# Graph layer, edge stage: local numbers spread over the partitions by TensorE instead of by a broadcasting DMA

## The chip, the cores and the metric

One core of one Trainium2 chip runs the whole layer in one launch. The metric is the device time of the launch in microseconds: the median of the runs. The kernel before takes 3270.97 us, the median of 3 runs between 3269.44 and 3274.89 us.

## The reference, cut to what matters

The layer normalises x (6250 nodes, 512 features), adds a graph attention over 100000 edges sorted by target node and a linear attention, and then a mixture of experts. The change lies in the graph attention alone, which computes, for 8 heads of 64 features:

```
e = el[src] + er[dst]                      # one score per edge and head
e = where(e >= 0, e, 0.2 * e)
exp_e = exp(e - segment_max(e, dst)[dst])
a = exp_e / segment_sum(exp_e, dst)[dst]
rst = segment_sum(feat_v[src] * a, dst)    # 512 features per node
```

The changed part prepares `er[dst]`, the target's half of the score, for every edge.

## The kernel before, in words

Nodes lie in 49 tiles of 128. Edges lie in steps of 128 edges, each step belonging to one node tile; there are 832 steps, worked in 52 chunks of U = 16 steps. The instruction order on every engine is written out by hand, and semaphores with counted values tie the engines together. `chunks` peels the first two and the last chunks, and loops over the rest two at a time.

For each step of a chunk c:

- GpSimd gathers the 128 rows `v_table[src]` (values of 512 features and 8 scores, 2080 bytes a row) by an indirect DMA (`values`, L637) into `vg`, which holds two chunks. The gathers for steps i and i+1 of a chunk wait until TensorE has done steps i and i+1 of the chunk two before (`step_mm`), because they overwrite its rows.
- VectorE multiplies the rows by their weights (`step`, L1192), and builds for four steps at a time the 0/1 matrix of local target numbers (`found`, L1198). Its signal `step_pv` lets TensorE take steps; TensorE waits for one step ahead of its own.
- TensorE adds the products into the two accumulating banks of the current node tile (`step`, `half`, L1575). When a step ends a tile, it closes the banks (L1565), waits until ScalarE has copied the sums (`snapshot`, L776), and opens them again. There are 49 such closings.

Woven into the steps of chunk c is the preparation of the chunk after it: the scores (`scored`, after VectorE's step 5), their running maximum (`run_max`, step 7), the link over the chunk's 32 ends (`linked`, step 9), the joined maximum (`joined_max`, step 11) and the shift (`shifted`, step 13), after which ScalarE takes the exponentials (`weights`, L764, its step 8). TensorE does small products between them: `turned_e` after its step 1 (L1545), `gathered_ends` after 3, `spread_ends` after 5, `turned_max` after 8 and `factors` after 13. Each engine works its list in order, so an early wait holds all that is behind it.

For the chunk two ahead `er[dst]` is prepared. A chunk has 16 x 128 local target numbers (0 to 127, bf16, 4 KB). `chunk_in` (L753, a DMA that ScalarE issues after its step 8) reads them from `local_table` and writes them to all 128 partitions, 512 KB in all. After its step 4 VectorE compares all 2048 columns with the partition's number (`turned_hot`, L1134) and gets `hot_t`, the transposed 0/1 matrices. TensorE multiplies them in four groups with the tile's scores (`expanded`, printed as L1397 with 24 columns, after steps 6, 10 and 14 and at the end of the chunk) into the bank `spread`; the last group of chunk c+1 signals `er_mm`, for which `turned_hot(c + 2)` waits. ScalarE lays the tile's scores out (`tile_scores`, L767) for these groups, one between every two snapshots. `scored` then sums `spread` (L1138) and, when all 16 gathers of its chunk have landed, adds the source's half (L1140).

Of the kernel before, what the change touches and what calls it, by code (L numbers as in the profile page):

```python
# [11 lines left out]
BF16 = mybir.dt.bfloat16  # L12
ALU = mybir.AluOpType
# [4 lines left out]
P = 128  # L18
N, D, E = 6250, 512, 100000
# [6 lines left out]
U = 16  # L26
# [3 lines left out]
NCH = ST // U  # L30
# [15 lines left out]
SPARE = 8  # L46
ROWS = X * CAP + SPARE * P
HALF = D // 2 + H // 2
DUMMY, ACC, PREP = 0, 2, 4
BETWEEN = (6, 10, 14)  # L50
FIRST = 64
CHUNK_TOP = FIRST * 2 ** U - 1
# [7 lines left out]
    "dummy_set", "e_gelu", "e_hhi", "e_hmm", "e_ht", "e_htp", "e_lin", "e_out", "e_sub", "e_tp", "e_xhi",  # L60
    "e_xt", "e_ymm", "ends_in", "ends_out", "er_mm", "er_set", "er_split", "ev_tp", "experts_in", "fac_in",
    "fl_mm", "fold_mm", "fold_out", "fold_v", "g_in", "g_mm", "g_out", "g_zero", "hot_t", "jn_den", "jn_m",
    "jn_x", "lg_mm", "lg_tp", "lg_xt", "lk_done", "lk_mm", "local_out", "m_in", "m_tp", "mx_b", "mx_mm",
    "mx_n1", "mx_n2", "mx_norm", "mx_out", "mx_q0", "mx_q1", "mx_q2", "mx_q3", "mx_qn", "mx_st0", "mx_st1",
    "mx_st2", "mx_st3", "p_exp", "p_row", "p_set", "pj_kexp", "pj_kf", "pj_kmin", "pj_ks", "pj_kv", "pj_q",
    "pj_qf", "pj_st0", "pj_st1", "pj_tp", "pj_tt", "pj_v", "pj_vout", "pj_x0", "pj_x1", "pj_x2", "pj_x3",
# [78 lines left out]
def wait_past(eng, sem, t, lag):  # L145

    if not isinstance(t, int) or t >= lag:
        eng.wait_ge(sem, t + (1 - lag))
# [7 lines left out]
def later(t, lag):  # L156

    return not isinstance(t, int) or t >= lag


def gps_layer(nc, x, src_rows, dst_rows, dst_last, w_src, b_src, w_dst, b_dst, w_val, b_val, attn_l,
# [3 lines left out]
    local_table = nc.dram_tensor("local_table", (TB * P, P), BF16, kind="Internal").ap()  # L165
# [11 lines left out]
    with ExitStack() as ctx:  # L177
# [15 lines left out]
        p_no = sb("p_no", [P, 1])  # L193
# [53 lines left out]
        def at(off, *shape, dt=None):  # L247
            n = int(np.prod(shape))
            assert off + n <= ARENA, (off, shape)
            v = arena[:, off:off + n]  # L250
            if dt is not None:
                v = v.bitcast(dt)
            if len(shape) == 2:
                v = v.rearrange("p (a b) -> p a b", a=shape[0])
            elif len(shape) == 3:
                v = v.rearrange("p (a b c) -> p a b c", a=shape[0], b=shape[1])
            return v
# [4 lines left out]
        o = 4 * KC * D + 4 * D + KC * 4 * H  # L262
# [15 lines left out]
        o = 26448  # L278
# [11 lines left out]
        o = -(-b_end // 8) * 8  # L290
# [16 lines left out]
        o = 26448  # L307
# [4 lines left out]
        o = a_end  # L312
# [7 lines left out]
        o = b_end  # L320
# [8 lines left out]
        o = 0  # L329
# [2 lines left out]
        fin = at(o, 2 * D + DH); o += 2 * D + DH  # L332
        er_cur = at(o, U * 3 * H // 2, dt=BF16); o += U * 3 * H // 2
        hot_t = at(o, U * P // 2, dt=BF16); o += U * P // 2
        locals_ = at(o, U * P, dt=BF16).rearrange("p (b n) -> p b n", b=2); o += U * P
        pen = at(o, 2, P + 1); o += 2 * (P + 1)
        assert o <= 26448, o
        o = b_end
# [12 lines left out]
        lg_xt = at(xt_at, 2, D)  # L351
        o = rows_at
# [4 lines left out]
        o = rows_at  # L357
# [4 lines left out]
        o = 0  # L362
# [7 lines left out]
        ones_b = sb("ones_b", [P, P], BF16)  # L370
# [23 lines left out]
        ps = ctx.enter_context(nc.psum_tensor("ps", [P, 8 * D], F32))  # L394
        bank = [ps[:, i * D:(i + 1) * D] for i in range(8)]
        key_sum = [bank[3], bank[6]]
        prep, spread = bank[PREP], bank[7][:, 0:U * 3 * H]
        sems = {}

        def s(name):  # L400
            name = REUSED.get(name, (name, 0))[0]
            if name not in sems:
                sems[name] = sem(name)
            return sems[name]
# [287 lines left out]
        def _(act):  # L692
# [57 lines left out]


            def chunk_in(c, b):
                act.dma_start(locals_[:, b, :], local_table[bass.ds(c * U, U), :].rearrange("s e -> (s e)").unsqueeze(0)  # L753
                              .broadcast_to([P, U * P])).then_inc(s(f"chunk_in{b}"), 16)
                act.dma_start(pen[:, b, :], pen_table[bass.ds(c * U, U), :].unsqueeze(1).broadcast_to([U, H, P + 1]))\
                    .then_inc(s(f"chunk_in{b}"), 16)

# [115 lines left out]
        def _(dve):  # L873
# [26 lines left out]
            n = 0  # L900
# [20 lines left out]
            for i in range(2):  # L921
                half = slice(i * HS, (i + 1) * HS)
                dve.tensor_scalar(d128[:, half], bank[4 + i][:, 0:HS], float(P), None, ALU.mult)
                last = dve.tensor_tensor(k_row[:, half], s_io[:, half], bank[4 + i][:, 0:HS], ALU.subtract)
# [33 lines left out]
            for i in range(2):  # L958
                half = slice(i * HS, (i + 1) * HS)
                dve.tensor_copy(first_d[:, half], bank[i][0:H, 0:HS])  # L960
                last = dve.tensor_copy(last_d[:, half], bank[2 + i][0:H, 0:HS])
# [166 lines left out]
            def of_steps(col):  # L1128
                return col.unsqueeze(2).broadcast_to([P, U, 2])

            def turned_hot(c, b, r):
                dve.wait_ge(s(f"chunk_in{b}"), 32 * (r + 1))
                wait_past(dve, s("er_mm"), c, 1)
                dve.tensor_scalar(hot_t, locals_[:, b, :], p_no[:], None, ALU.is_equal).then_inc(s("hot_t"), 1)  # L1134

            def scored(c, b, r):
                dve.wait_ge(s("er_mm"), c + 1)
# [67 lines left out]
            def chunk(c, b, r, own):  # L1205
                more = not (isinstance(c, int) and c == NCH - 1)
                n, q = 1 - b, (r if b == 0 else r + 1)
                for i in range(U):
                    if i % V == 0:
                        found(c * U + i, i)  # L1210
                    if i == 0:
                        dve.wait_ge(s("p_exp"), c + 1)
                    step(i, b)
                    if i == 3 and later(c, 1):
                        factored(c)
                        rescaled(c)
                    if not more:
                        continue
                    if i == 4 and not (isinstance(c, int) and c == NCH - 2):
                        turned_hot(c + 2, b, r + 1)  # L1220
                    elif i == 5:
                        scored(c + 1, n, q)
                    elif i == 7:
                        run_max(c + 1, n)
                    elif i == 9:
                        linked(c + 1)
                    elif i == 11:
                        joined_max(c + 1, n)
                    elif i == 13:
                        shifted(c + 1, n)  # L1230
            dve.wait_ge(s("mx_out"), NT)
            dve.memset(halves(ps[:, DUMMY * D:(DUMMY + 2) * D], D)[:, :, 0:HALF], 0.0).then_inc(s("dummy_set"), 1)
            turned_hot(0, 0, 0)
            scored(0, 0, 0)
            run_max(0, 0)
            linked(0)
            joined_max(0, 0)
            shifted(0, 0)
            turned_hot(1, 1, 0)
            chunks(dve, chunk, lambda c, n: (None,) * n, 0)  # L1240

            def weights_lo(c):
# [149 lines left out]
        def _(pe):  # L1392
            def product(dst, pairs, opened=True, closed=True):

                n = len(pairs)
                for i, (a, b) in enumerate(pairs):
                    last = pe.matmul(dst, a, b, start=(opened and i == 0), stop=(closed and i == n - 1))  # L1397
                return last
# [132 lines left out]

            def expanded(c, g):
                if g == 0:
                    pe.wait_ge(s("hot_t"), c + 1)
                    wait_past(pe, s("e_lin"), c, 1)
                pe.wait_ge(s("er_set"), c * (U // V) + (g + 1))
                for i in range(g * V, g * V + V):
                    cols = slice(i * 3 * H, (i + 1) * 3 * H)
                    last = product(spread[:, cols], [(hot_t[:, i * P:(i + 1) * P], er_cur[:, cols])])
                if g == U // V - 1:  # L1540
                    last.then_inc(s("er_mm"), 1)

            def turned_e(c):
                pe.wait_ge(s("e_lin"), c + 1)
                pe.transpose(prep[:, 0:P], e_flat, ident[:]).then_inc(s("ev_tp"), 1)  # L1545
# [9 lines left out]
            def turned_max(c):  # L1555
                pe.wait_ge(s("m_in"), c + 1)
                pe.transpose(prep[:, 2 * P:3 * P], m_t, ident[:]).then_inc(s("m_tp"), 1)
# [35 lines left out]
            def chunk(c, b, r, own):  # L1593
                word = own[0][1]
                more = not (isinstance(c, int) and c == NCH - 1)
                ahead = not (isinstance(c, int) and c >= NCH - 2)
                if later(c, 1):
                    pe.wait_ge(s("rescaled"), c)
                    for h in range(2):
                        pe.matmul(sums[h], ident[:], acc_kept[:, h, :], start=True, stop=False)  # L1600
                for i in range(U):
                    step(c * U + i, i, b, word)
                    if not more:
                        continue
                    if i == 1:
                        turned_e(c + 1)
                    elif i == 3:
                        gathered_ends(c + 1)
                    elif i == 5:
                        spread_ends(c + 1)  # L1610
                    elif i == 8:
                        turned_max(c + 1)
                    elif i == 13:
                        factors(c + 1)
                    elif i in BETWEEN and ahead:
                        expanded(c + 2, BETWEEN.index(i))
                if more:
                    empty(False, True).then_inc(s("acc_shut"), 1)
                if ahead:
                    expanded(c + 2, U // V - 1)  # L1620
            pe.wait_ge(s("mx_out"), NT)
            pe.wait_ge(s("dummy_set"), 1)
            pe.wait_ge(s("er_split"), 5)
            for g in range(U // V):
                expanded(0, g)
            turned_e(0)
            gathered_ends(0)
            spread_ends(0)
            turned_max(0)
            for g in range(U // V):  # L1630
                expanded(1, g)
            empty(True, False).then_inc(s("tile_sum"), 1)
# [126 lines left out]
```

## Time and profile before

| | |
|---|---|
| median of 3 runs | 3270.97 us |
| the profiled execution, its own time | 3272.46 us |
| its span, first to last instruction | 3270.6 us |
| granted TensorE clock over the span | 0.83 |
| busy: TensorE / VectorE / ScalarE / GpSimd | 70% / 55% / 32% / 39% |
| edge stage | about 806 to 2238 us of the span |

In a row, a time is in microseconds unless it is marked otherwise, "x8" counts instructions, and brackets give how long the engine had been idle before the group and what ended that. L12 is line 12 of the kernel before. PE is TensorE, DVE is VectorE, ACT is ScalarE, POOL is GpSimd.

### The profile page before, as it was taken

What the parts mean: (1) busy time and instruction counts of PE and PEld (TensorE: products, weight loads), DVE (VectorE), ACT (ScalarE), POOL (GpSimd) and SP (SyncE); (2) the same over time, 40 slices, a digit from 0 to 9 for tenths busy, and PEclk for the clock granted to TensorE, in tenths of its full rate; (3) what the DMA queues carried; (4) which work ended last, traced back from release to release, by engine and by line L of the source; (5) the groups of instructions that cost most, each with busy time, mean ns of one, the idle gap of its engine ahead of it and who ended that gap; (6) DMA issues with size and microseconds to landing.
All of it is one profiled execution on the core that took longest, in us unless ns stands there. A gap on an engine that the chain in (4) does not pass through costs nothing. (4 is left out here: it accounts for less than half of the span.)

```text
span 3270.6 us, 50353 instructions
## 1 busy us (share of the span) xinstructions
PE 2297.1 (70%) x11245; PEld 1745.2 (53%) x11246; DVE 1812.1 (55%) x3898; ACT 1034.5 (32%) x2749; POOL 1284.2 (39%) x1406
## 2 busy tenths in 40 slices
PE   4999999665777778787877777874333349999300
PEld 3777777322555555555555555553333348888200
DVE  5444444587766766666666666663543324444333
ACT  0111111001444444444444444443533313333100
POOL 0000000300666666666666566550343342222344
PEclk9999999798888888888888889886555569999655
DMA  3121222654666666666666666654556534444576
GB/s 123 52 73 65 73 65 68 218 168 144 186 179 182 185 182 185 185 186 191 186 188 182 185 183 192 180 165 171 161 133 134 128 75 146 144 147 147 186 245 237
DMA packets 238376, 508.79 MB, mean 156 GB/s; under 512 B 50320, under 2 KB 76432, under 8 KB 238208
## 3 DMA queue, kind: packets, MB, share of 16 engines
q0 software_dynamic: 85936, 274.85, 28.4%
q1 hardware_dynamic: 134752, 196.94, 19.5%
q10 hardware_dynamic: 17520, 35.44, 3.4%
q14 instruction: 146, 1.20, 0.1%
q8 instruction: 22, 0.36, 0.1%
HBM read 394.73 MB, written 112.37 MB: 155 GB/s over the span
## 5 line engine op out<-in xcount | busy, mean ns | idle before, releaser
L637 POOL DMA_INDIRECT arena<-v_table,idx x832 | 864.8, 1039 | 719.3 <-PE ps L1575 511.5
L1575 PE MATMUL ps<-arena 128*128 128x260 f32 x3328 | 949.3, 434 | 0.7 <-DVE arena L1192 0.7
L1575 PEld LDWEIGHTS ps<-arena 128*128 128x128 f32 x3328 | 676.6, 214 | 119.1 <-issue 6.3
L776 ACT ACTIVATE arena<-ps x832 | 501.9, 603 | 302.1 <-issue 194.9
L1192 DVE TENSOR_TENSOR arena<-arena 128x512 f32<-128x512 f32 x832 | 537.8, 686 | 0.0
L1397 PE MATMUL ps<-arena 128*128 128x24 bf16 (+4 forms) x1994 | 398.5, 331 | 126.9 <-DMA arena<-q_table 71.9
L1402 PE MATMUL ps<-ident,arena 128*128 128x128 f32 x1128 | 213.1, 307 | 301.3 <-DVE arena L1270 244.1
L1397 PEld LDWEIGHTS ps<-arena 128*128 128x128 f32 (+1 forms) x1994 | 264.6, 192 | 264.4 <-issue 98.6
L1402 PEld LDWEIGHTS ps<-ident,arena 128*128 128x128 f32 x1128 | 150.6, 159 | 322.7 <-DVE arena L1270 249.1
L767 ACT ACTIVATE arena<-arena 128x24 bf16 x832 | 179.7, 216 | 199.8 <-issue 154.4
L677 POOL DMA_INDIRECT arena<-xn_table,e_idx x105 | 99.3, 945 | 279.7 <-PE ps L1402 263.2
L614 POOL TENSOR_SCALAR ag<-ag 128x1 f32<-128x1 f32 x49 | 10.7, 219 | 488.8 <-DVE ag L1009 488.7
L1349 DVE TENSOR_TENSOR xt_lo<-ps,xt_hi 128x512 fp32r<-128x512 f32 x105 | 72.6, 692 | 211.3 <-ACT xt_hi L857 211.3
L688 POOL DMA_INDIRECT arena<-y_table,slot_of x98 | 100.0, 1020 | 128.3 <-DVE arena L1388 76.2
L834 ACT ACTIVATE arena<-arena,r_den 128x64 f32<-128x64 f32 x392 | 98.6, 334 | 155.8 <-DVE r_den L1255 155.7
L1198 DVE TENSOR_TENSOR arena<-col_no,arena 128x512 f32<-128x512 f32 x208 | 141.6, 681 | 1.3
L1397 PE MATMUL ps<-w_hi,xt_hi 128*128 x420 | 128.1, 305 | 2.8 <-DVE xt_lo L1349 2.8
L1252 DVE TENSOR_SCALAR r_den<-arena 128x8 f32<-128x8 f32 x49 | 8.4, 171 | 217.3 <-DMA arena<-agg 217.2
L1545 PE MATMUL ps<-ident,arena 128*128 128x128 f32 x52 | 21.5, 413 | 150.2 <-DVE arena L1141 150.1
L1140 DVE TENSOR_TENSOR arena<-arena 128x128 f32<-128x128 f32 x52 | 15.2, 292 | 189.9 <-DMA arena<-v_table,idx 189.6
L1397 PE MATMUL ps<-w_hi,xt_lo 128*128 x420 | 118.8, 283 | 0.0
L1565 PE MATMUL ps<-zeros 1*128 1x260 bf16 x298 | 65.2, 305 | 76.3 <-ACT arena L776 76.3
(263 smaller groups left out, 3656.6 us busy)
## 6 DMA issues: line engine op xcount, KB each, us to landing
y_table<-arena SPq DMA_DIRECT2D x105, 256.0 KB, 2.4
arena<-local_table ACTq DMA_DIRECT2D x52, 512.0 KB
arena<-in_x SPq DMA_DIRECT2D x98, 256.0 KB, 2.8
arena<-v_table,idx POOLq DMA_INDIRECT x832
v_table<-arena SPq DMA_DIRECT2D x49, 260.0 KB, 3.0
agg<-arena SPq DMA_DIRECT2D x49, 260.0 KB
arena<-agg SPq DMA_DIRECT2D x49, 260.0 KB, 4.6
x_mix<-arena SPq DMA_DIRECT2D x49, 256.0 KB, 2.7
```

The source lines that it names most:

```text
L637: pool.indirect_dma_start(vg[:, j % 2 * U + i, :], None, v_table, bass.IndirectOffsetOnAxis(ap=idx[:, j, i:i + 1], axis=0))\
L677: pool.indirect_dma_start(xg[:, j % 4, :], None, xn_table, bass.IndirectOffsetOnAxis(ap=e_idx[:, j:j + 1], axis=0)).then_inc(s(f"eg_in{j % ...
L688: pool.indirect_dma_start(cy[:, j * TOP + k, :], None, y_table, bass.IndirectOffsetOnAxis(ap=slot_of[:, t, k:k + 1], axis=0)).then_inc(s(f ...
L767: last = act.activation(er_cur[:, i * 3 * H:(i + 1) * 3 * H], er_flat[:, bass.ds(d * (3 * H), 3 * H)], ACT.Copy)
L776: act.activation(halves(fin[:, bass.ds(room, DH)], HALF), halves(ps[:, bass.ds(room, 2 * D)], D)[:, :, 0:HALF], ACT.Copy).then_inc(s("act_ ...
L834: last = act.activation(da[:, j, cols], da[:, j, cols], ACT.Copy, scale=r_den[:, j, h:h + 1])
L1192: return dve.tensor_tensor(out_[:, :, 0:D // 2].rearrange("p i (h f) -> p i h f", h=H // 2), in_[:, :, 0:D // 2].rearrange("p i (h f) -> p ...
L1198: dve.tensor_tensor(hot[:, i // V], col_no[:].unsqueeze(1).broadcast_to([P, V, P]), dst_local[:, bass.ds(t, V)].unsqueeze(2).broadcast_to( ...
L1349: dve.tensor_tensor(xt_lo[:, slot, :], bank[slot], xt_hi[:, slot, :].bitcast(F32), ALU.subtract)\
L1397: last = pe.matmul(dst, a, b, start=(opened and i == 0), stop=(closed and i == n - 1))
L1402: last = pe.transpose(dst[:, c * P:(c + 1) * P], src[:, c * P:(c + 1) * P], ident[:])
L1575: return pe.matmul(sums[h], hot[:, i // V, i % V, :], vg[:, b * U + i, h * HALF:(h + 1) * HALF], start=False, stop=False)
```

## The change

The local numbers go to partition 0 only (`locals_` is cut to one partition, and `chunk_in` loses its broadcast: 4 KB instead of 512 KB). TensorE multiplies a row of ones (1 x 128) with the numbers (1 x 512, four times a chunk) and so has them on all partitions in PSUM, in two banks that the edge stage left empty, 1024 numbers at a time. VectorE compares each half from there.

```diff
+        local_all = ps[:, LOCAL * D:(LOCAL + 2) * D]
 def chunk_in(c, b):
-    act.dma_start(locals_[:, b, :], local_table[bass.ds(c * U, U), :].rearrange("s e -> (s e)").unsqueeze(0)
-                  .broadcast_to([P, U * P])).then_inc(s(f"chunk_in{b}"), 16)
+    act.dma_start(locals_[:, b, :], local_table[bass.ds(c * U, U), :].rearrange("s e -> (s e)").unsqueeze(0))\
+        .then_inc(s(f"chunk_in{b}"), 16)
-def turned_hot(c, b, r):
-    dve.wait_ge(s(f"chunk_in{b}"), 32 * (r + 1))
-    wait_past(dve, s("er_mm"), c, 1)
-    dve.tensor_scalar(hot_t, locals_[:, b, :], p_no[:], None, ALU.is_equal).then_inc(s("hot_t"), 1)
+def turned_hot(c, h):
+    if h == 0:
+        wait_past(dve, s("er_mm"), c, 1)
+    dve.wait_ge(s("lc_mm"), 2 * c + (h + 1))
+    dve.tensor_scalar(hot_t[:, h * 2 * D:(h + 1) * 2 * D], local_all, p_no[:], None, ALU.is_equal).then_inc(s("hot_t"), 1)
     # VectorE, chunk c
-    if i == 4 and not (isinstance(c, int) and c == NCH - 2):
-        turned_hot(c + 2, b, r + 1)
+    if i in (4, 6) and not (isinstance(c, int) and c == NCH - 2):
+        turned_hot(c + 2, i // 2 - 2)
     # TensorE
 def expanded(c, g):
     if g == 0:
-        pe.wait_ge(s("hot_t"), c + 1)
         wait_past(pe, s("e_lin"), c, 1)
+    if g % 2 == 0:
+        pe.wait_ge(s("hot_t"), 2 * c + (1 + g // 2))
+def locals_in(c, b, r, h):
+    if h == 0:
+        pe.wait_ge(s(f"chunk_in{b}"), 32 * (r + 1))
+    if later(c, 1) or h:
+        pe.wait_ge(s("hot_t"), 2 * c + h)
+    for i in range(2):
+        cols = slice((2 * h + i) * D, (2 * h + i + 1) * D)
+        last = product(local_all[:, i * D:(i + 1) * D], [(ones_b[0:1, :], locals_[:, b, cols])])
+    last.then_inc(s("lc_mm"), 1)
     # TensorE, chunk c: first thing, ahead of the wait for `rescaled`
+    if ahead:
+        locals_in(c + 2, b, r + 1, 0)
     # and after step 2
+        elif i == 2 and ahead:
+            locals_in(c + 2, b, r + 1, 1)
```

The same pieces are called once each for chunks 0 and 1 ahead of the loop.

## Rows read from the trace of the kernel before

**Rows 1.** The page's group of the issues, and the edge stage in one window.

```profile
arena<-local_table ACTq DMA_DIRECT2D x52, 512.0 KB
...
806.00:2238.00 1432.00, 1124.70 (x5060) 814.74 (x5060) 957.97 (x2178) 636.59 (x1748) 847.67 (x849) 0.87 0.60 179
```

**Rows 2.** Waits of the edge stage: total us, times, longest us.

```profile
POOL arena L637 <- PE ps L1575: 511.5, 194, 185.1
ACT factor_h L760 <- DVE factor_h L1157: 210.2, 46, 9.9
PE ps L1545 <- DVE arena L1141: 150.1, 43, 8.2
```

**Rows 3.** Timeline of one chunk (start us, us, what), lines left out.

```profile
1531.15 0.31 ACT L764 ACTIVATE arena<-arena 128x128 f32<-128x128 f32 x1 [1.65 <-DVE arena L1174]
...
1538.46 1.33 POOL L637 DMA_INDIRECT arena<-v_table,idx  x1 [0.30 <-issue]
...
1538.79 0.26 PE L1397 MATMUL ps<-arena 128*128 128x24 bf16 x4 [1.32 <-ACT arena L767]
...
1538.90 1.12 PE L1600 MATMUL ps<-arena,ident 128*128 128x260 f32 x4
...
1539.49 0.82 DVE L1134 TENSOR_SCALAR arena<-arena,p_no 128x2048 bf16<-128x2048 bf16 x1
...
1542.36 1.14 PE L1575 MATMUL ps<-arena 128*128 128x260 f32 x4
...
1543.91 0.95 POOL L637 DMA_INDIRECT arena<-v_table,idx  x1 [0.30 <-issue]
...
1548.22 0.29 DVE L1140 TENSOR_TENSOR arena<-arena 128x128 f32<-128x128 f32 x1 [6.85 <-DMA arena<-v_table,idx]
...
1548.97 0.47 PE L1545 MATMUL ps<-ident,arena 128*128 128x128 f32 x1 [5.47 <-DVE arena L1141]
...
1549.24 3.28 PE L1575 MATMUL ps<-arena 128*128 128x260 f32 x8
1550.03 0.42 DVE L1145 TENSOR_TENSOR_SCAN arena<-arena,ps 128x128 f32<-128x128 f32 x1
...
1551.08 0.19 DVE L1147 TENSOR_TENSOR b_ends<-mask_s,arena 128x32 f32<-128x32 f32 x1
...
1552.45 0.23 PE L1397 MATMUL ps<-b_ends,sel_h 128*8 128x32 f32 x2
...
1553.30 0.94 POOL L637 DMA_INDIRECT arena<-v_table,idx  x1 [5.84 <-PE ps L1575]
...
1554.54 1.86 POOL L637 DMA_INDIRECT arena<-v_table,idx  x1 [0.30 <-issue]
```

**Rows 4.** L1140 between 868 and 1086 us, and between 1856 and 2142 us.

```profile
L1140 DVE TENSOR_TENSOR arena<-arena x9: 291/292/293, 870.7 to 1084.5; 128x128 f32<-128x128 f32 x9
...
  DMA arena<-v_table,idx: 45.0, 9
...
L1140 DVE TENSOR_TENSOR arena<-arena x11: 291/292/294, 1857.6 to 2140.6; 128x128 f32<-128x128 f32 x11
...
  DMA arena<-v_table,idx: 28.2, 11
```

**Rows 5.** The same line in the whole span.

```profile
L1140 DVE TENSOR_TENSOR arena<-arena x52: 291/292/294, 805.6 to 2194.7; 128x128 f32<-128x128 f32 x52
```

**Rows 6.** The nearest product: durations min/median/max in ns.

```profile
L1565 PE MATMUL ps<-zeros x298: 269/279/421, 813.6 to 2237.8; 1*128 1x260 bf16 x149
```

**Rows 7.** Groups of VectorE by form: busy us, mean ns of one.

```profile
L1134 DVE TENSOR_SCALAR arena<-arena,p_no 128x2048 bf16<-128x2048 bf16 x52 | 40.3, 775 | 5.2 <-DMA arena<-pen_table 4.7
L1025 DVE TENSOR_SCALAR arena<-ps 128x512 f32<-128x512 f32 x49 | 33.9, 692 | 72.4 <-PE ps L1397 72.4
L1181 DVE TENSOR_SCALAR r_all<-ps 128x8 f32<-128x8 f32 x51 | 8.2, 161 | 51.0 <-PE ps L1397 50.6
```

More of the change, by code:

```diff
@@ L48 @@
 HALF = D // 2 + H // 2
-DUMMY, ACC, PREP = 0, 2, 4
+DUMMY, ACC, PREP, LOCAL = 0, 2, 4, 5
 BETWEEN = (6, 10, 14)
@@ L62 @@
     "fl_mm", "fold_mm", "fold_out", "fold_v", "g_in", "g_mm", "g_out", "g_zero", "hot_t", "jn_den", "jn_m",
-    "jn_x", "lg_mm", "lg_tp", "lg_xt", "lk_done", "lk_mm", "local_out", "m_in", "m_tp", "mx_b", "mx_mm",
+    "jn_x", "lc_mm", "lg_mm", "lg_tp", "lg_xt", "lk_done", "lk_mm", "local_out", "m_in", "m_tp", "mx_b", "mx_mm",
     "mx_n1", "mx_n2", "mx_norm", "mx_out", "mx_q0", "mx_q1", "mx_q2", "mx_q3", "mx_qn", "mx_st0", "mx_st1",
@@ L334, in gps_layer @@
         hot_t = at(o, U * P // 2, dt=BF16); o += U * P // 2
-        locals_ = at(o, U * P, dt=BF16).rearrange("p (b n) -> p b n", b=2); o += U * P
+        locals_ = at(o, U * P, dt=BF16)[0:1, :].rearrange("p (b n) -> p b n", b=2); o += U * P
         pen = at(o, 2, P + 1); o += 2 * (P + 1)
@@ L1232, in _ @@
             dve.memset(halves(ps[:, DUMMY * D:(DUMMY + 2) * D], D)[:, :, 0:HALF], 0.0).then_inc(s("dummy_set"), 1)
-            turned_hot(0, 0, 0)
+            turned_hot(0, 0)
+            turned_hot(0, 1)
             scored(0, 0, 0)
@@ L1238, in _ @@
             shifted(0, 0)
-            turned_hot(1, 1, 0)
+            turned_hot(1, 0)
+            turned_hot(1, 1)
             chunks(dve, chunk, lambda c, n: (None,) * n, 0)
@@ L1623, in _ @@
             pe.wait_ge(s("er_split"), 5)
+            for h in range(2):
+                locals_in(0, 0, 0, h)
             for g in range(U // V):
@@ L1629, in _ @@
             turned_max(0)
+            for h in range(2):
+                locals_in(1, 1, 0, h)
             for g in range(U // V):
```

## The prediction, written before the changed kernel ran

> **What bounds the kernel now.** I read the page first, for where the change can matter: the stage that loads `local_table` is the edge stage, some 1432 us of the span, in which TensorE is busy for 1125 us, GpSimd for 848, VectorE for 958, and the DMA engines for 0.60 of the time [rows 1]. No engine is full, so the stage must be held by a ring of waits. The totals of the waits name its members: GpSimd's gathers wait for TensorE's steps, ScalarE for VectorE's link, and TensorE for the scores of the next chunk, 150 us in 43 pieces [rows 2]. The timeline then shows the ring closing [rows 3]:
>
> - TensorE has finished its step 1 at 1543.50 (1542.36 + 1.14) and stands still for 5.47 us before `turned_e` at 1548.97. Call that start T.
> - It waits for VectorE's L1140, which has waited 6.85 us for the last of the 16 gathers, issued from 1543.91 to 1544.86: 3.36 us from the end of its issue to 1548.22, and 0.75 more to T.
> - Behind T, TensorE does steps 2 and 3 in 3.28 us, until 1552.52, and only then may GpSimd issue gather 2 of the following chunk, at 1553.30, T + 4.33.
> - From gather 2 on GpSimd needs 0.95 us for each plus 0.30 between them: 14 x 1.25 - 0.30 = 17.2 us, and what lengthens some of them (1.33 and 1.86 us in these rows) comes on top, so about 18.3 to 18.6. Then the landing again.
>
> 4.33 + 18.4 + 3.0 (landings lie around the 3.36 shown) + 0.75 is 26.5, and the early chunks have indeed 213.8 / 8 = 26.7 us from one L1140 to the next; the later ones 283.0 / 10 = 28.3 [rows 4]; all 52 on average (2194.7 - 805.6) / 51 = 27.24 [rows 5]. In the late ones a closing makes TensorE wait for ScalarE's snapshot, GpSimd catches up with TensorE and waits for it within the chunk. By the average, (27.24 - 26.7) / (28.3 - 26.7) = 0.34 of the chunks, some 18 of 52, count as late ones and 34 as early ones.
>
> So what lies between T and step 3 is on the path of every chunk; what delays TensorE from step 4 on is on it as soon as GpSimd has no lead; what is done before T is covered by TensorE's wait (5.47 us here, 150.1 / 52 = 2.9 on average).
>
> **The change part by part.**
>
> *The broadcast goes.* 52 x 512 KB is 26.6 MB, of 179 GB/s x 1432 us = 256 MB in the stage [rows 1], a tenth. It is issued behind ScalarE's L764 (1531.15), 13 us before the last gather of the ring [rows 3], and the engines are at 0.60, so a backlog is gone by then. Gathers are paced by GpSimd's issue, not by their bytes. I take 0; the bound below is a tenth of the 3.36 us landing, -0.34 us a chunk. The issue itself stays; ScalarE's queue has the same two DMAs.
>
> *First pair of products, at the top of the chunk.* Each is 1 row by 512 columns. The same form with 260 columns takes 0.28 us (median) and up to 0.42, at the full and the half clock [rows 6]; 252 columns more at 2.4 or 1.2 GHz add 0.105 or 0.21. A pair, overlapped, is 2 x 0.213 + 0.18 = 0.6 us at full, 2 x 0.427 + 0.2 = 1.05 at half clock (estimates from that row; 0.18 is 0.28 less its 260 columns at 2.4 GHz). Queued behind it are L1600 and steps 0 and 1, all before T: covered by the wait where that is over 0.6 us. Uncovered it costs the whole 0.6. I take 0 in early chunks, 0.3 in late ones.
>
> *First comparison.* It now waits for that pair instead of for `er_mm` alone (+0.6 and about 0.3 for the signal), and takes, from 512 columns of PSUM in 692 ns and 8 in 161 [rows 7], 692 + 512 x 531 / 504 = 1.23 us instead of 0.78: 1.3 us later in all. Behind it stand VectorE's step 5, L1138 and then the wait for the gathers, 5.0 us per chunk early and 2.6 late [rows 4]. Covered; without cover 1.3.
>
> *Second pair, between step 2 and step 3.* It is on the ring. TensorE has just stood still, and the two steps took 3.28 us where a step takes 1.14 elsewhere in the same rows: the half clock. So the pair costs 1.05. Against it: if TensorE stands still for less time before T, the steps behind T come nearer to 2 x 1.14 = 2.28, up to 1.0 less. I take half of that: +0.55. Bounds -0.4 (0.6 at full clock less 1.0) and +1.05. Its wait for `hot_t` costs nothing: VectorE does that comparison ahead of the scores for which T itself waits.
>
> *Second comparison, after VectorE's step 6.* This is the new wait that I expect to matter. VectorE is done with step 6 at about T + 0.5, but the pair is ready only after `turned_e` (0.3), step 2 (half of 3.28 = 1.65) and 1.05: T + 3.0. The comparison runs from T + 3.1 to T + 4.3. Queued behind it: step 7 (0.65), then `run_max`, which took from 1550.03 to 1551.27, 1.24 us. It ends at T + 6.2 instead of T + 2.3. TensorE's `gathered_ends`, at 1552.45 = T + 3.5 before, waits for it: T + 6.2, 2.7 later, of which 0.8 to 1.05 is the pair itself. Steps 4 and 5 follow 2.7 later, done at about T + 8.4. GpSimd's gather 4 is ready at T + 4.33 + 0.55 + (0.94 + 1.86 + 0.6) = T + 8.3 and finds step 5 not quite signalled (signal to issue is 0.8 at 1552.52 to 1553.30): +0.8. `spread_ends` then waits for `linked`, also about 3.8 later, some 0.5 after step 5, which touches gather 6 by 0.1. From there TensorE gains on GpSimd (2.28 against 2.5 us for two). Sum +0.9 in an early chunk; bounds 0 and 2.7. In a late chunk, where GpSimd already waits for TensorE inside the chunk, the 2.7 comes through whole and the pair is contained in it.
>
> *The port.* The gather beside the old comparison took 1.33 us instead of 0.95 (issued 1538.46, comparison from 1539.49) [rows 3]. If the comparisons from PSUM leave GpSimd alone, -0.38; I take -0.35, with 0 as the other bound.
>
> The Trainium skill (GPSIMD Engine Reference, Specifications) says that GpSimd's SBUF interfaces are shared with VectorE and contend with two-port modes and with instructions of two SBUF inputs. The first half would take the 0.38 away, since PSUM is no SBUF source; the second would have VectorE's two-input products lengthen the gathers, and with VectorE busy for 958 of 1432 us [rows 1] the plain gather still takes 0.94 to 0.95 us [rows 3], so this trace does not bear it out. By the page alone the sum per early chunk would be the same.
>
> *Prologue.* Chunks 0 and 1 have no cover: 2 x (1.2 + 2.46 - 0.78) is 6, of which the second half lies beside other work: 3 us.
>
> *Sum.* Early chunk: 0.55 + 0.9 - 0.35 = +1.1. Late chunk: 2.7 + 0.3 - 0.35 = +2.65, less 0.3 that the clock gives back when TensorE stands less: +2.35. 34 x 1.1 + 18 x 2.35 + 3 = 37.4 + 42.3 + 3 = 82.7. The profiled execution took 3272.46 us, so 3355; it lies 1.5 above the median of the runs, which gives 3353.7, and I say 3353. TensorE's new work is only 52 x 4 products, some 63 us at 0.3 each.
>
> **The rivals.**
>
> *Only the products count.* If GpSimd's 1.86 us gather or its spacing leaves enough lead, the later `gathered_ends` hides, also in late chunks. Then +0.55 - 0.35 = 0.2 to 1.05 - 0.35 = 0.7 per chunk, +13 to +39 with the prologue: 3284 to 3310. For it: TensorE's 2.28 against 2.5. Against: 2.7 us is more than one spacing.
>
> *Another ring closes.* `run_max`, the link and the shift all end 3.8 us later, and with them L764, from which ScalarE needs until 1538.79, 7.6 us, for its remaining snapshots and layouts before TensorE can end the chunk. TensorE's next chunk then starts 3.8 + 0.6 = 4.4 us later against its wait of 2.9 on average. Where T itself moves 1.1 to 2.35, that leaves most chunks just covered; where the cover is less than 4.4, the shift goes once round the ring per chunk. If it decides everywhere, 52 x (4.4 - 0.35) = 211, and half of that if in every second chunk: 3380 to 3480. ScalarE's 210 us of waiting for the link [rows 2] speak for its being close.
>
> *Faster.* VectorE's comparison arrives early enough only if T comes late for TensorE's sake, not the gathers'. Then landing -0.34, port -0.38, the clock gives back the whole 1.0 against a pair of 0.6: -1.1 per chunk, 52 x 1.1 = 57, 3214. It decides as soon as the half clock behind T disappears and the wait at `gathered_ends` is under half a microsecond. Against it stands the order of the lists: VectorE's comparison is ahead of `run_max`, and TensorE's pair is behind step 2, whatever the speeds.
>
> *Nothing measurable.* The pair pays for the port and the landing: within 6.5 us (0.2%, about what a measurement of this kernel can tell from no change).
>
> **How the numbers follow.** Forecast 0.58, only the products 0.17, the other ring 0.13, faster 0.06, nothing 0.06. The forecast's own bounds are 3315 (clock gives back 1.0, waits half as long) to 3395 (pair at full price and 2.7 in half of the chunks). The range leaves out the faster case, nothing measurable, and the upper half of the other ring: 3285 to 3410. Slower by over 0.2%: 0.58 + 0.17 + 0.13 = 0.88; within 0.2%: 0.06; faster: 0.06.
>
> **What would show it.** Between one L1140 and the next: 27.8 us early and 30.6 late. VectorE idle before the second comparison, with TensorE's pair as its releaser, about 2.5 us a chunk. `gathered_ends` waiting for b_ends about 1.8 us, where it never waited. Gather 2 at T + 4.9. The comparison of 1024 columns at 1.23 us. GpSimd's gather beside it at 0.95. The wait before L1140 1 to 3 us shorter, but still there. Wrong it would be if the loop's length stayed at 26.7 early (then GpSimd's lead hides the second comparison), or if the wait before L1140 vanished, with TensorE late for T (then the other ring holds).

## The result, and the profile after

The changed kernel takes 3449.0 us (median of 8 runs, 3439.0 to 3464.3) against 3272.3 us (3268.9 to 3277.9) for the kernel before on the same chip: ratio 1.0542, interval 1.0518 to 1.0567, 177 us slower. The forecast was slower, 3353, with 3410 as the upper end; the time lies where the rival "another ring closes" had put it, but in the traces that rival's sign is missing (see the rivals below).

The loss lies in the edge stage: the last L1142 (the L1140 of before) starts at 2364.0 us instead of 2194.7, which is 169 of the 173 us by which the two profiled spans differ. The first line is the stage in the changed kernel's windows (time, busy and count of PE, PEld, DVE, ACT, POOL, granted clock, DMA share, GB/s); it answers to the window of [rows 1], 1594 us here for the 1432 us there.

```profile
806.00:2400.00 1594.00, 1289.71 (x5240) 871.62 (x5238) 1055.80 (x2231) 634.55 (x1746) 844.38 (x849) 0.81 0.51 145
```

The granted clock fell from 0.87 to 0.81, the DMA share from 0.60 to 0.51. The period of the ring is read from the line that adds the source's half of the scores, in the whole span (it answers to [rows 5]), and early and late in the stage with the wait before it ([rows 4]):

```profile
L1142 DVE TENSOR_TENSOR arena<-arena x52: 291/293/320, 806.7 to 2364.0; 128x128 f32<-128x128 f32 x52
...
L1142 DVE TENSOR_TENSOR arena<-arena x9: 291/293/302, 880.6 to 1116.4; 128x128 f32<-128x128 f32 x9
...
  DMA arena<-v_table,idx: 26.6, 9
...
L1142 DVE TENSOR_TENSOR arena<-arena x11: 291/293/293, 1976.4 to 2301.2; 128x128 f32<-128x128 f32 x11
...
  DMA arena<-v_table,idx: 22.3, 11
```

(2364.0 - 806.7) / 51 = 30.54 us a chunk instead of 27.24; 235.8 / 8 = 29.5 early (27.8 forecast) and 324.8 / 10 = 32.5 late (30.6 forecast). VectorE still waits for the gathers before this line, 3.0 and 2.0 us: the same ring holds, and it has become longer. The waits of the stage name the new members (compare [rows 2]):

```profile
POOL arena L638 <- PE ps L1590: 701.4, 252, 191.3
ACT factor_h L761 <- DVE factor_h L1159: 330.2, 47, 11.6
...
DVE arena L1136 <- PE ps L1401: 123.5, 75, 4.5
...
PE ps L1560 <- DVE arena L1143: 87.1, 39, 5.1
...
PE ps L1401 <- DVE b_ends L1149: 79.4, 49, 2.1
```

GpSimd's wait for TensorE's steps grew from 511.5 to 701.4 us. VectorE waits for TensorE's products before its comparisons, and TensorE for the ends, in 49 pieces, as it hardly ever did. One chunk of the changed kernel shows how these hang together (start us, us, what; it answers to [rows 3], T is now 911.13):

```profile
911.13 0.48 PE L1560 MATMUL ps<-ident,arena 128*128 128x128 f32 x1 [4.64 <-DVE arena L1143]
911.40 1.94 PE L1590 MATMUL ps<-arena 128*128 128x260 f32 x4
913.27 1.03 PE L1401 MATMUL ps<-arena,ones_b 1*128 1x512 bf16 x2
914.23 2.10 PE L1590 MATMUL ps<-arena 128*128 128x260 f32 x4
914.34 1.28 DVE L1136 TENSOR_SCALAR arena<-ps,p_no 128x1024 bf16<-128x1024 f32 x1 [2.67 <-PE ps L1401]
...
917.12 0.95 POOL L638 DMA_INDIRECT arena<-v_table,idx  x1 [6.95 <-PE ps L1590]
917.19 0.19 DVE L1149 TENSOR_TENSOR b_ends<-mask_s,arena 128x32 f32<-128x32 f32 x1
...
917.43 0.28 PE L1401 MATMUL ps<-b_ends,sel_h 128*8 128x32 f32 x2 [1.10 <-DVE b_ends L1149]
917.64 3.84 PE L1590 MATMUL ps<-arena 128*128 128x260 f32 x8
...
922.25 0.95 POOL L638 DMA_INDIRECT arena<-v_table,idx  x1 [2.73 <-PE ps L1590]
```

The pair takes 1.03 us behind step 2. VectorE has waited 2.67 us for it; the comparison runs from T + 3.2, the ends are written at T + 6.25, and TensorE takes them at T + 6.3. Then steps 4 and 5 need 3.84 us instead of 2, at the half clock, and gather 4, ready some 2.7 us before, is issued at T + 11.1. The half clock is a granted clock of 0.50, 1.2 of 2.4 GHz, and here it is one stretch: it begins while TensorE stands before T and lasts through the pair, the wait for the ends and steps 4 and 5. The windows give 1.00 from 905 to 909 us, 0.50 from 911 to 926, and 1.00 from 927 on:

```profile
905.00:909.00 4.00, 1.49 (x7) 0.95 (x5) 1.55 (x3) 2.98 (x9) 3.13 (x5) 1.00 0.69 181
911.00:926.00 15.00, 13.77 (x36) 8.79 (x37) 10.94 (x26) 2.46 (x7) 4.09 (x4) 0.50 0.30 82
927.00:930.00 3.00, 3.00 (x19) 2.51 (x18) 2.59 (x5) 0.94 (x3) 2.39 (x3) 1.00 0.35 99
```

The kernel before, in a chunk with T at 871.46, is back at 1.00 by 877, 5.5 us behind T:

```profile
869.50:876.00 6.50, 4.54 (x12) 3.20 (x13) 4.85 (x12) 0.04 (x1) 0.94 (x1) 0.50 0.34 104
877.00:880.00 3.00, 3.00 (x18) 2.27 (x17) 2.67 (x10) 1.85 (x6) 2.39 (x3) 1.00 0.41 105
```

The legs of the ring, in us, are means over 47 chunks, worked out from each chunk's start times in the traces. They are T to gather 2; the waits of gathers 3 to 15 beyond their 0.30 spacing; what gathers take over 0.95 us each; the landing; and the wait of `gathered_ends`, which is no leg but stands within the waits. Then comes the half clock that each chunk saw, and in the last column the time that TensorE takes for steps 4 and 5. The experiments below stand in the same table. The leg from L1142 to T is left out; it is 0.81 before, 0.88 after, and stands in the text where it differs.

| kernel | us | period | T to gather 2 | waits 3 to 15 | lengthened | landing | ends wait | half clock | steps 4, 5 |
|---|---|---|---|---|---|---|---|---|---|
| before | 3272 | 27.59 | 4.41 | 0.99 | 1.37 | 2.86 | 0.05 | 7.3 | 2.26 |
| after | 3449 | 30.90 | 4.79 | 3.82 | 1.41 | 2.82 | 1.58 | 11.6 | 3.15 |
| DMA only | 3277 | 27.50 | 4.34 | 0.92 | 1.43 | 2.86 | 0.05 | 6.6 | 2.34 |
| products only | 3321 | 28.69 | 5.13 | 1.26 | 1.49 | 2.85 | 0.00 | 9.4 | 2.88 |
| comparisons only | 3303 | 28.08 | 4.26 | 1.64 | 1.30 | 2.89 | 0.52 | 7.5 | 2.33 |
| pair early | 3317 | 28.65 | 3.92 | 2.12 | 1.25 | 2.80 | 0.72 | 8.3 | 2.23 |
| filled | 3393 | 30.02 | 4.74 | 2.63 | 1.70 | 2.82 | 0.70 | 8.4 | 2.29 |
| comparison late (14) | 3415 | 30.38 | 5.55 | 1.15 | 2.86 | 2.86 | 0.00 | 11.4 | 3.07 |
| comparison late (15) | 3437 | 30.98 | 5.84 | 0.90 | 3.42 | 2.86 | 0.00 | 12.3 | 3.03 |
| train broken | 3358 | 29.44 | 5.30 | 1.33 | 1.99 | 2.84 | 0.00 | 10.5 | 3.05 |
| both late | 3247 | 27.19 | 4.23 | 0.86 | 1.35 | 2.78 | 0.06 | 5.9 | 2.35 |
| both late, filled | 3262 | 27.25 | 4.08 | 0.83 | 1.31 | 2.81 | 0.03 | 5.9 | 2.35 |

Of the change's +3.31 us a chunk, +2.83 is GpSimd waiting for TensorE's steps 4 and onward (+2.17 before gather 4, +0.62 before gather 6), +0.38 the leg up to gather 2. Steps 4 and 5 themselves take 0.89 longer: they ran at the half clock for the greater part in 31 of the 47 chunks, against 5 before. In 20 of the 31 the low stretch had begun ahead of the wait for the ends, as in the chunk shown; in 11 it began in that wait or behind it.

### The profile page after: what moved, and what is told of

Read it like the earlier page. It is cut to its first block and busy times, and to the rows that moved or that the text cites. A ratio compares the mean times of both kernels' runs of the same rounds, so it can differ in the third digit from the quotient of the medians.

```text
span 3443.7 us, 50997 instructions
## 1 busy us (share of the span) xinstructions
PE 2468.5 (72%) x11453; PEld 1807.2 (52%) x11454; DVE 1910.9 (55%) x3950; ACT 1035.4 (30%) x2749; POOL 1282.4 (37%) x1406
## 5 line engine op out<-in xcount | busy, mean ns | idle before, releaser
L638 POOL DMA_INDIRECT arena<-v_table,idx x832 | 864.6, 1039 | 892.7 <-PE ps L1590 701.4
L1590 PE MATMUL ps<-arena 128*128 128x260 f32 x3328 | 1029.0, 459 | 0.0
L1590 PEld LDWEIGHTS ps<-arena 128*128 128x128 f32 x3328 | 710.8, 226 | 158.0 <-issue 34.2
L1406 PE MATMUL ps<-ident,arena 128*128 128x128 f32 x1128 | 213.8, 308 | 301.2 <-DVE arena L1274 243.9
L1136 DVE TENSOR_SCALAR arena<-ps,p_no 128x1024 bf16<-128x1024 f32 x104 | 133.4, 1282 | 128.2 <-PE ps L1401 128.0
L1401 PE MATMUL ps<-w_lo,xt_hi 128*128 x420 | 118.2, 281 | 0.0
L1194 DVE TENSOR_TENSOR arena<-ps,r_all 128x512 f32<-128x512 f32 x51 | 35.3, 692 | 142.0 <-PE ps L1580 142.0
```

What stands on the lines that cost most here:

```text
L638: pool.indirect_dma_start(vg[:, j % 2 * U + i, :], None, v_table, bass.IndirectOffsetOnAxis(ap=idx[:, j, i:i + 1], axis=0))\
L1136: dve.tensor_scalar(hot_t[:, h * 2 * D:(h + 1) * 2 * D], local_all, p_no[:], None, ALU.is_equal).then_inc(s("hot_t"), 1)
L1194: return dve.tensor_tensor(out_[:, :, 0:D // 2].rearrange("p i (h f) -> p i h f", h=H // 2), in_[:, :, 0:D // 2].rearrange("p i (h f) -> p ...
L1406: last = pe.transpose(dst[:, c * P:(c + 1) * P], src[:, c * P:(c + 1) * P], ident[:])
L1590: return pe.matmul(sums[h], hot[:, i // V, i % V, :], vg[:, b * U + i, h * HALF:(h + 1) * HALF], start=False, stop=False)
```

## The experiments

Every kernel was compared with the kernel before on its chip; the ratios are those. The differences given are (ratio - 1) x 3272 us, so that the chips' small differences stay out; by that the change itself is +177. Some edits are shown shortened: what a small helper does is written in place.

**The comparison behind VectorE's step 14.**

```diff
-    if i in (4, 6) and not (isinstance(c, int) and c == NCH - 2):
-        turned_hot(c + 2, i // 2 - 2)
+    if i in (4, 14) and not (isinstance(c, int) and c == NCH - 2):
+        turned_hot(c + 2, i // 14)
```

> The changed kernel with one edit: VectorE does the second comparison after its step 14 instead of after step 6; TensorE's second pair of products stays after step 2. Theory A (the order of VectorE's list: the comparison stands ahead of run_max and waits for TensorE's pair, so TensorE waits for the ends, stands still, and runs at the half clock behind it): the wait of gathered_ends (79.4 us in 49 pieces after the change) goes to under 10 us, the gathers' wait for steps 3 to 5 falls from 3.0 to under 0.7 us a chunk, and of the 177 us only the pair on the ring is left, 0.5 to 1 us a chunk: 3300 to 3325 us. Theory B (TensorE's additional products and the lower clock they bring are the cost, wherever VectorE stands): no more than a third comes back, 3390 or more. Theory C (VectorE's longer comparisons, 2.56 us instead of 0.78, are the cost): the same instructions are still there, 3420 or more.

3415.0 us, ratio 1.045 (1.0409 to 1.049). The two waits did what theory A said: `gathered_ends` waited once (1.2 us in all), and the gathers' waits fell from 3.82 to 1.15. The time did not follow: +147, only 30 us came back, and the 90 us by which the time lies over theory A's 3325 need other causes. The leg to gather 2 grew to 5.55, 1.14 above before where the change has 0.38. Steps 4 and 5 still took 3.07 us: they run at the half clock here without a wait for the ends. The leg "lengthened" rose by 1.45 us a chunk. The trace shows what that is:

```profile
928.99 0.68 DVE L1194 TENSOR_TENSOR arena<-arena 128x512 f32<-128x512 f32 x1
929.49 4.01 POOL L638 DMA_INDIRECT arena<-v_table,idx  x1 [0.30 <-issue]
929.59 0.68 DVE L1200 TENSOR_TENSOR arena<-col_no,arena 128x512 f32<-128x512 f32 x1
930.19 2.49 DVE L1194 TENSOR_TENSOR arena<-arena 128x512 f32<-128x512 f32 x4
932.60 0.16 DVE L1183 TENSOR_SCALAR r_all<-ps 128x8 f32<-128x8 f32 x1
```

A gather takes 4.01 us instead of 0.95. It was issued 0.10 us ahead of a train of five VectorE instructions with two SBUF inputs each (0.68 + 2.49 us), while a sixth, from 928.99, was still running, and ends 0.82 us behind the last. There are 26 such gathers in this trace, 79.7 us over 0.95 each, and 2 each in the traces of before and after. The end is the telling part. Counted over the edge stage, 169 of the 170 gathers over 1.2 us in this trace end 0.80 to 0.84 us behind the end of a 128x512 VectorE instruction with two SBUF inputs, and so do 100 of 107 before and 109 of 114 after; of the gathers under 0.96 us it is 15 of 533, 51 of 502 and 22 of 535.

**Both late**: TensorE's pair goes from behind step 2 to behind step 9 as well.

```diff
     # TensorE, chunk c
+    if i == 9 and ahead:
+        locals_in(c + 2, b, r + 1, 1)
-    elif i == 2 and ahead:
-        locals_in(c + 2, b, r + 1, 1)
     # and VectorE as in the comparison behind step 14
```

> The changed kernel with both moved: TensorE's second pair after step 9, VectorE's second comparison after step 14. Theory A: nothing new is left between the transpose of the scores and step 3, so the ring has its old length, 3265 to 3285 us, and it beats the late comparison alone by 20 to 50 us. Theory B: as with the late comparison alone, within 10 us of it, since the products are the same in number. Theory C: 3420 or more.

3247.3 us, ratio 0.9915 (0.9883 to 0.9948), -28: faster than both kernels, and a little below what any theory gave. All the instructions of the change are in it. So neither the products nor the comparisons from PSUM cost much as such; their places do. Rivals B and C fall as explanations of the 177 us. Why it is faster than the kernel before is not shown: the leg to gather 2 and the waits are 0.18 and 0.13 shorter, the half clock 5.9 instead of 7.3 us a chunk.

**The products only.** The kernel before with `locals_in(c + 2, b, r + 1, 0)` at the top of the chunk and `locals_in(c + 2, b, r + 1, 1)` behind step 2, without the waits for `hot_t` and without `lc_mm`; nobody reads the banks.

> The kernel before (broadcasting DMA, one comparison from SBUF) with TensorE's two pairs of products added where the change puts them, their result unused. Theory A: costs only the pair on the ring, 0.4 to 1 us a chunk, +20 to +50 us: 3290 to 3325. Theory B: most of the 177 us, 3390 or more.

3321.5 us, ratio 1.0142 (1.0085 to 1.0199), +46: at the upper end of theory A. T to gather 2 is longer by 0.72, and the half clock rose from 7.3 to 9.4 us a chunk. TensorE never waits for the ends in it, and still ran steps 4 and 5 at the half clock in 28 of 47 chunks (2.88 us, 2.26 before). The low clock there thus comes with the pair's place behind step 2, and not only with a new standstill; by what the pair does it, no run shows.

**Filled.** The changed kernel with six products ahead of the wait for the ends.

```diff
     elif i == 3:
+        for _ in range(6):
+            pe.transpose(bank[7][:, 3 * P:4 * P], col_no[:], ident[:])
         gathered_ends(c + 1)
```

> The changed kernel with six 128 x 128 products of constants, unused, ahead of gathered_ends: they fill some 1.6 us of the 2.06 us for which TensorE stands there. If the half clock behind that stall is a part of the cost (half clock for 11.0 us a chunk after the change against 7.3 before), steps 4 and 5 run at full clock and 0.5 to 1.5 us a chunk come back: 3370 to 3425 us. If only the wait itself counts and not the clock, nothing comes back: 3440 to 3470.

3392.7 us, ratio 1.036 (1.0326 to 1.0394), +118: 59 us less than the change, with more work in it. The stage's windows, the changed kernel first, then the filled one:

```profile
820.00:2360.00 1540.00, 1250.91 (x5084) 845.92 (x5084) 1021.69 (x2156) 615.60 (x1700) 843.97 (x849) 0.82 0.52 149
```

```profile
820.00:2320.00 1500.00, 1230.81 (x5392) 850.20 (x5393) 1020.34 (x2159) 616.07 (x1703) 858.28 (x849) 0.86 0.54 153
```

The granted clock is back at 0.86, and the half clock per chunk at 8.4 us. The gathers' waits fell from 3.82 to 2.63 though VectorE comes to the ends no sooner (T to `gathered_ends` 5.60 against 5.58). Steps 4 and 5 take 2.29 us instead of 3.15, near the 2.26 of before. So 59 of the 177 us, a third, come back with TensorE's clock.

**The pair early**, ahead of the transpose of the scores, with both comparisons where the change has them.

```diff
     if i == 1:
+        if ahead:
+            locals_in(c + 2, b, r + 1, 1)
         turned_e(c + 1)
-    elif i == 2 and ahead:
-        locals_in(c + 2, b, r + 1, 1)
```

> The changed kernel with one edit: TensorE's second pair of products goes ahead of the transpose of the scores (turned_e), where TensorE waits for the gathers anyway; both comparisons stay after VectorE's steps 4 and 6. Theory A (the place of the pair behind the transpose is the cost: it lies on the ring itself, and VectorE's second comparison has to wait for it ahead of run_max): VectorE no longer waits before that comparison, run_max comes 1.3 us later instead of 3.8, gathered_ends stays within 0.5 us of its old place: 3260 to 3300 us. Theory C (the comparisons from PSUM ahead of run_max are the cost, waiting or not): 3340 or more.

3316.7 us, ratio 1.0143 (1.0125 to 1.0162), +47. Three quarters of the loss is gone with one line moved by one step, and steps 4 and 5 are back at 2.23 us although TensorE still waits 0.72 for the ends. It missed theory A's 3300 by 17 us. The next run prices the comparisons ahead of `run_max` alone; and the pair is not free in its new place: the leg from L1142 to T grew from 0.81 to 1.40, while T to gather 2 fell by 0.49.

**The comparisons only.** The kernel before, VectorE's one comparison replaced by two from PSUM behind steps 4 and 6, against constants: the edge sums are not the reference's.

```diff
-    dve.wait_ge(s(f"chunk_in{b}"), 32 * (r + 1))
-    wait_past(dve, s("er_mm"), c, 1)
-    dve.tensor_scalar(hot_t, locals_[:, b, :], p_no[:], None, ALU.is_equal).then_inc(s("hot_t"), 1)
+    if h == 0:
+        dve.wait_ge(s(f"chunk_in{b}"), 32 * (r + 1))
+        wait_past(dve, s("er_mm"), c, 1)
+    dve.tensor_scalar(hot_t[:, h * 2 * D:(h + 1) * 2 * D], local_all, p_no[:], None, ALU.is_equal).then_inc(s("hot_t"), 1)
```

> The kernel before (broadcasting DMA still issued) with VectorE's one comparison replaced by two halves from PSUM after steps 4 and 6, against constants written once, so without TensorE's products and without a wait for them; the edge sums are not the reference's. Theory A (the longer comparisons lie in VectorE's slack, only 1.28 us of them ahead of run_max): +0 to +20 us, 3270 to 3290. Theory C (they are the cost): 3340 or more. If the comparison from PSUM spares GpSimd's gathers, up to 0.35 us a chunk less, 3255 to 3270.

3302.7 us, ratio 1.009 (1.007 to 1.011), +29, more than the 20 of theory A. The 1.28 us ahead of `run_max` make TensorE wait 0.52 us for the ends and the gathers 0.65 longer. So theory C holds a sixth of the loss.

**The DMA only.**

```diff
+    if isinstance(c, int) and c < 2:
+        ...
+    else:
+        act.dma_start(locals_[0:1, b, :], local_table[bass.ds(c * U, U), :].rearrange("s e -> (s e)").unsqueeze(0))\
+            .then_inc(s(f"chunk_in{b}"), 16)
```

> The kernel before with the DMA of the local numbers cut to one partition (4 KB) from chunk 2 on; VectorE still compares all 2048 columns from SBUF, on 127 partitions against the numbers of chunks 0 and 1, so the edge sums are not the reference's. This is what the change takes away, alone. Theory A (the 512 KB were hidden): within 8 us of before. Rival (they slowed the gathers' landing by a tenth, 0.3 us a chunk, or more): 3230 to 3258.

3276.7 us, ratio 1.0016 (1.0000 to 1.0032). What the change takes away was worth nothing: the landing is 2.86 us with it and without.

**One step later still**: `i in (4, 15)`, the comparison at `i // 15`.

> The kernel with the late comparison, moved on from VectorE's step 14 to step 15. With the comparison after step 14 a gather of 4.0 us stood in most chunks (1.5 us of lengthened gathers a chunk more than before), issued just as VectorE began an unbroken train of two-input instructions. If that is an accident of the phase between GpSimd and VectorE, one step's difference moves it away: lengthened gathers back to 1.4 us a chunk, 3320 to 3360 us. If it is a cost of the late comparison as such, it stays: 3400 to 3430.

3436.8 us, ratio 1.0496 (1.0474 to 1.0518). The accident did not go away, it grew: 34 gathers over 3 us, 100.2 us over 0.95 each. Taking them off the +162 leaves +62, and for the comparison behind step 14 147 - 80 = +67. Apart from these gathers the two kernels are thus nearly the same, some 65 us over before, about what their longer legs to gather 2 cost (1.14 and 1.43 us over 51 periods, 58 and 73 us).

**The train broken**: a memset of one column between VectorE's steps 1 and 2, in the kernel with the comparison behind step 14.

```diff
     step(i, b)
+    if i == 1:
+        dve.memset(broken[:], 0.0)
```

> The kernel with the late comparison (VectorE's step 14) and one small addition: a memset of one column between VectorE's steps 1 and 2, in the middle of the train of the 0/1 matrices and four steps that a gather of 4.0 us always spanned (25 such gathers in that kernel's trace, 76.6 us over 0.95 each; 34 and 100.2 us with the comparison after step 15). If what holds the gather is that VectorE's two-input instructions follow each other without a break, or if the place of the gather against the train matters, the long gathers end earlier or move away: fewer than 5 over 3 us, 3330 to 3360 us. If they have another cause, they stay, 3400 to 3430. What is left over before is then the pair on the ring: +50 to +80 us.

3357.8 us, ratio 1.0248 (1.0206 to 1.0291), +81: 66 us less for an added instruction. The gathers of the kernel without the memset, and of the one with it (durations min/median/max in ns):

```profile
L638 POOL DMA_INDIRECT arena<-v_table,idx x832: 940/946/4067, 592.3 to 2337.2; - x167
```

```profile
L639 POOL DMA_INDIRECT arena<-v_table,idx x832: 942/949/2856, 592.6 to 2288.4; - x167
```

None is over 3 us. But 15 now take 2.79 to 2.86 us, and one of them shows what the memset does:

```profile
977.35 2.79 POOL L639 DMA_INDIRECT arena<-v_table,idx  x1 [0.30 <-issue]
977.43 0.68 DVE L1201 TENSOR_TENSOR arena<-col_no,arena 128x512 f32<-128x512 f32 x1
978.03 1.90 DVE L1195 TENSOR_TENSOR arena<-arena 128x512 f32<-128x512 f32 x3
979.26 0.06 DVE L1218 MEMSET broken<- 128x1 f32 x1
979.85 0.68 DVE L1195 TENSOR_TENSOR arena<-arena 128x512 f32<-128x512 f32 x1
```

The gather starts at the same place, 0.08 us ahead of the train, and ends at 980.14, 0.82 us behind the memset at 979.32 and not behind the whole train. So a held gather is held until the first break of the train. The held gathers now cost 28 us over 0.95 each instead of 80, most of the 66 us gained.

The place alone does not decide which gather is held. Of the gathers that start 0.07 to 0.17 us ahead of such a train, 26 of 39 are held in the kernel without the memset, 15 of 39 in the one with it, none of 35 in the kernel before, and none of 27 with both late. What decides is open.

**Both late, filled**: eight products of one row of zeros by 260 columns into the open accumulators ahead of `turned_e`.

```diff
     if i == 1:
+        for k in range(8):
+            nothing(sums[k % 2], HALF, False, False)
         turned_e(c + 1)
```

> The kernel with both moved behind (pair after step 9, comparison after step 14), which was faster than before, plus eight 1 x 260 products of zeros into the open accumulators ahead of turned_e, where TensorE stands for 2.1 us a chunk on average. If they keep the clock up behind the wait (5.9 us of half clock a chunk in that kernel), steps 2 and 3 run faster and 0.3 to 1 us a chunk comes back: 3200 to 3235 us. If they only delay the transpose in the chunks where TensorE does not stand, or do not count for the clock: 3245 to 3290.

3262.4 us, ratio 0.9971 (0.995 to 0.9992): the second branch came out. The half clock stayed at 5.9 us a chunk. Why the six 128 x 128 products in the other place helped and these did not is open: they differ in kind, number and place.

## Why the prediction was wrong

*The side and the new wait were right.* The second comparison started at T + 3.2 (3.1 forecast), `run_max` ended at T + 6.25 (6.2), `gathered_ends` at T + 6.3 (6.2) in a chunk that stood before T. In chunks at the full clock it came at T + 4.9. The pair took 1.03 us (1.05), the comparison 1.28 (1.23).

*The broadcast goes, 0*: right, by the run with the DMA alone.

*First pair and first comparison, covered*: right on the whole; the wait before L1142 fell from 5.0 (L1140) to 3.0 us early and from 2.6 to 2.0 late, and stayed.

*Second pair, +0.55 on the ring*: +0.38 in the change itself, right. Alone in the kernel before it cost +0.72.

*The port, -0.35*: wrong. The lengthened gathers add up to 1.41 us a chunk against 1.37, and 1.30 with the comparisons alone. That the comparison read SBUF is not what lengthened the gather of 1.33 us in [rows 3]: the changed kernel has one of 1.35 us at the same place, with the comparison from PSUM beside it. What both stand beside is a two-input instruction of VectorE, behind whose end they end by 0.82 us: 1539.79 behind 1538.97 before, 905.06 behind 904.24 after. The prediction set this aside, because plain gathers of 0.95 us stand beside such instructions too; many do, but nearly all the lengthened ones end at that distance from one. The first line is from the kernel before, the others from the changed one:

```profile
1538.29 0.68 DVE L1198 TENSOR_TENSOR arena<-col_no,arena 128x512 f32<-128x512 f32 x1
...
903.55 0.69 DVE L1194 TENSOR_TENSOR arena<-arena 128x512 f32<-128x512 f32 x1
...
903.71 1.35 POOL L638 DMA_INDIRECT arena<-v_table,idx  x1 [0.31 <-issue]
...
904.15 1.28 DVE L1136 TENSOR_SCALAR arena<-ps,p_no 128x1024 bf16<-128x1024 f32 x1
```

*The step that failed* is in the second comparison: "Steps 4 and 5 follow 2.7 later, done at about T + 8.4", and from it "Sum +0.9 in an early chunk". It priced steps 4 and 5 at 2 us, the full clock. The half clock was charged to step 2 and the pair and taken as over behind them. In the chunk shown it was not: the steps took 3.84 us, done at T + 10.35, and gather 4 waited 2.73 us instead of 0.8. On average they took 3.15 us, 2.26 before. In all chunks the waits grew by 2.83 us against a forecast of 0.9 early and 2.7 late, 1.5 on average. The filled kernel, whose steps 4 and 5 are back at 2.29 us, has 2.63 - 0.99 = 1.64 of these, about the forecast, and gives back 59 us. The difference, 1.3 us over 51 periods or 67 us, and the port's 0.35 over 52 chunks, 18 us, make up most of the 94 us between the 83 forecast and the 177 measured. With the measured legs the ring closes: (0.38 + 2.83) x 51 = 164 of the 168 us by which its 51 periods grew (1557.3 against 1389.1). Why the clock stays low there is shown in part: it does so also with the products alone, where TensorE never stands for the ends, and it does not with the pair early or with six products more. The statement "from there TensorE gains on GpSimd" was right: in the changed kernel gathers 8 to 15 wait no longer than before.

*How the loss adds up.* Products alone +46, comparisons alone +29: 75. Together, in the places that the change gives them, +177. The other 102 us exist only in the combination, in which VectorE waits for TensorE's pair ahead of `run_max`. They go when the pair comes early (+47) or when both come late (-28); with the comparison alone moved behind step 14 the waits go, but the long gathers come.

*The rivals.* "Another ring closes" gave the better number (3380 to 3480) for a reason that did not come true: it would have let VectorE's wait before L1142 vanish and brought TensorE late for T. The wait is still there in 50 pieces, 124.9 us, and T follows L1142 after 0.88 us, 0.81 before. "Only the products count" is what the products cost alone, 3321, beside the upper end of its 3310. "Faster" was tied to the clock behind T; a faster kernel exists, but by another order of the two lists, which that rival's text took as fixed.

## What to carry to other kernels

A wait laid into a list ahead of a chain that other engines follow can cost twice: the wait, and TensorE's clock behind it. Do not take it that a low stretch ends where it ended before: with new work or a new wait in it, price the steps behind at both levels. Before a new operation is rejected, move it: the same instructions cost 177 us behind steps 2 and 6 and gave 28 us behind steps 9 and 14. A moved operation may also bring gathers and VectorE's trains together in another way, so compare the legs of the ring, not only the total.

## What the runs showed of the hardware

An indirect DMA on GpSimd that takes 0.95 us otherwise can be held until an unbroken run of VectorE instructions with two SBUF inputs ends, and itself ends 0.80 to 0.84 us behind it. Of the gathers over 1.2 us, 100 of 107 (before), 109 of 114 (after) and 169 of 170 (comparison behind step 14) end so. Ahead of a train of five the gather takes 3.9 to 4.1 us: 26 and 34 gathers in the two late-comparison kernels, 2 before. A one-column memset between the third and the fourth of the train makes that 2.79 to 2.86 us, 15 gathers. The long ones start between 0.20 us before and 0.02 us behind the start of the train's first instruction, but of those that start there many are not held, with both late none of 27; what decides is open. The Trainium skill (GPSIMD Engine Reference, Specifications) names contention with VectorE instructions of two SBUF inputs. I had set that half of the rule aside because gathers of 0.95 us stand beside such instructions everywhere; these runs bear it out, for a part of the gathers.

TensorE's granted clock over the stage (from 820 us to 2180, 2360 and 2320 us) was 0.87 before, 0.82 after the change and 0.86 with six unused products a chunk more, which made the kernel 59 us faster. Four products of one row by 512 columns a chunk, two of them behind step 2, with no new wait of TensorE's for the ends, raised the half clock from 7.3 to 9.4 us a chunk (products only); eight products of one row by 260 columns ahead of the transpose left it at 5.9.
